# Zero fills spread over the stages, a root on VectorE, and a wider spread of the last scatters in a deformable convolution with experts

## The edit

It has four parts. (1) Stage one: normalizing, the table's stores and all that follows come one step later behind the statistics, blocks are loaded two steps ahead and not three, and one more step is run ahead of the loop. (2) The 40 zero fills of `usort`, which were issued two to a step of stage one from slot 0 on, are issued at slots of their own: the first buffer's 20 over slots 44 to 91, from the zeros in SBUF; the second's 20 over slots 96 to 162, from a block of zeros in HBM; each buffer's users wait for its own fills. (3) The power -0.5 of the second normalization, one operation on GpSimd at slot 9 of a super, becomes on VectorE, at slot 6, a shift, a subtraction from a constant, and three Newton steps of three operations, each waiting for the one before. (4) The sixteen tokens of group (24, 28) are scattered over slots 528 to 556, not 528 to 543, and the results of group (20, 24) are gathered over slots 570 to 589, not 570 to 585. The other tiles and results keep their slots.

```diff
--- before.py
+++ after.py
@@ -31,9 +31,9 @@
 
 
 A_STEPS = BLOCKS + 1
-SCALE, XNORM, TABLE, A_TURN, VERT, V_COPY, SHIFT, OFFS_ADD = 1, 1, 2, 2, 3, 4, 4, 5
+SCALE, XNORM, TABLE, A_TURN, VERT, V_COPY, SHIFT, OFFS_ADD = 1, 2, 3, 3, 4, 5, 5, 6
 A_LAST = OFFS_ADD + 1
-LOADED, AHEAD, PARTS = 5, 3, 4
+LOADED, AHEAD, PARTS = 5, 2, 4
 A_FIRST, A_END = 5 + A_LAST, BATCH * A_STEPS + A_LAST
 BLOCKS_AT = PARTS * (BATCH * A_STEPS + VERT - A_FIRST)
 NV = 3 * NOFF
@@ -41,11 +41,13 @@
 
 GROUPS = ((0, 4), (4, 8), (8, 12), (12, 16), (16, 20), (20, 24), (24, 28), (28, 31), (31, 32))
 STEPS = (3.55, 3.55, 3.55, 3.55, 3.55, 3.55, 2.2, 1.0, 1.0)
-COMB_STEPS = (2, 2, 2, 2, 2, 1, 1, 1, 1)
+COMB_STEPS = (2, 2, 2, 2, 2, 1.3, 1, 1, 1)
 COMB_LAGS = (13, 13, 13, 13, 13, 13, 7, 7, 7)
 SCATTERS = (24, 24, 24, 24, 24, 24, 24, 28, 20)
-SCATTER_STEPS = (2, 2, 2, 2, 2, 2, 1, 0.5, 0.5)
+SCATTER_STEPS = (2, 2, 2, 2, 2, 2, 1.9, 0.5, 0.5)
 SORT_IN = (0, 1, 0, 1, 0, 1, 0, 1, 0)
+
+FILL_FROM, FILL_STEPS = (44, 96), (2.5, 3.5)
 ROWS, TILE = P, 2 * P
 UR, KEPT = 12, 16
 NXIN, NACC, NYG, NW = 3, 4, 3, 2
@@ -54,10 +56,12 @@
 COLS, LEAD, MOST = 32, 16, 32
 
 
-X_LOAD, SUM0, SUM1, POW, NORM, TURN, LOGIT, TOP = -9, -3, 4, 9, 8, 9, 13, 14
+X_LOAD, SUM0, SUM1, ROOT, NORM, TURN, LOGIT, TOP = -9, -3, 4, 6, 8, 9, 13, 14
 HOT, COUNT, TW, STARTS, PLACE, POS = 15, 16, 16, 17, 18, 19
 LOAD, X_TURN, X_COPY, L1, PICK, GELU, L2, Y_COPY = -3, 0, 1, 2, 2, 3, 4, 4
 TOPS = 2 + 2 * BT + 1
+NEWTON = 3
+ROOT_OPS = 2 + 3 * NEWTON
 
 
 def tokens(g):
@@ -81,10 +85,10 @@
         for j in range(tiles(g)):
             x += STEPS[g] if j else 0
             tile_slot.append(int(x))
-        c = max(c + 1, int(x) + COMB_LAGS[g])
+        c = max(int(c) + 1, int(x) + COMB_LAGS[g])
         for n in range(tokens(g)):
             c += COMB_STEPS[g] if n else 0
-            comb_slot.append(c)
+            comb_slot.append(int(c))
     return scatter_slot, tile_slot, comb_slot
 
 
@@ -181,7 +185,8 @@
     plans = nc.dram_tensor("plans", [SUPERS, P, 2 * PLAN], fp32, kind="Internal").ap()
     sort_tiles = [max(tiles(g) for g in range(len(GROUPS)) if SORT_IN[g] == n) for n in range(2)]
     usort = [nc.dram_tensor(f"usort{n}", [sort_tiles[n] * TILE, C], fp32, kind="Internal").ap() for n in range(2)]
-    fills = [usort[n][j * TILE:(j + 1) * TILE, :] for n in range(2) for j in range(sort_tiles[n])]
+    zeros = nc.dram_tensor("zeros", [TILE, C], fp32, kind="Internal").ap()
+    fill_at = {FILL_FROM[n] + int(j * FILL_STEPS[n]): (n, j) for n in range(2) for j in range(sort_tiles[n])}
     ysort = [nc.dram_tensor(f"ysort{n}", [tiles(n) * TILE, C], fp32, kind="Internal").ap() for n in range(NG)]
     tables_v = [table.rearrange("(y x) (a c) -> y x a c", x=WIDE, a=2) for table in tables]
     x_blocks = x.rearrange("b (n r) w c -> (b n) (r w) c", r=2 * BT).rearrange("n (t p) c -> n p t c", p=P)
@@ -214,7 +219,7 @@
 
         stats, mv = sb("stats", [P, BT, 6]), sb("mv", [P, BT, 2])
         veps, rstd, mhalf = sb("veps", [P, BT]), sb("rstd", [P, BT]), sb("mhalf", [P, BT])
-        std = sb("std", [P, BT])
+        std, slope, half_bits = sb("std", [P, BT]), sb("slope", [P, BT]), sb("half_bits", [P, BT], i32)
         std1, mean = sb("std1", [P, KEPT, BT]), sb("mean", [P, KEPT, BT])
         logit, top8, topi = sb("logit", [P, BT, NE]), sb("top8", [P, BT, 8]), sb("topi", [P, BT, 8], u32)
         topf, gap, tnh = sb("topf", [P, COLS // 2, 2]), sb("gap", [P, COLS // 2]), sb("tnh", [P, COLS // 2])
@@ -264,8 +269,9 @@
 
         s_ident, s_first, s_const, s_wc, s_blocks = (sem(n) for n in ("s_ident", "s_first", "s_const", "s_wc", "s_blocks"))
         plan_out, plan_in = sem("plan_out"), [sem(f"plan_in{h}") for h in range(2)]
-        s_zero, s_border, s_row, s_edge, s_half, s_fill = (
-            sem(n) for n in ("s_zero", "s_border", "s_row", "s_edge", "s_half", "s_fill"))
+        s_zero, s_border, s_row, s_edge, s_half, s_zeros = (
+            sem(n) for n in ("s_zero", "s_border", "s_row", "s_edge", "s_half", "s_zeros"))
+        s_fill = [sem(f"s_fill{n}") for n in range(2)]
 
         a_x = [sem(f"a_x{r}") for r in range(XR)]
         a_tab = [sem(f"a_tab{r}") for r in range(XR)]
@@ -349,12 +355,11 @@
                 if i == 4:
                     sp.dma_start(wc_sb[:], wc).then_inc(s_wc, 16)
 
-            def fill(j):
-
-                if j < len(fills):
-                    if j == 0:
-                        sp.wait_ge(s_row, 3)
-                    sp.dma_start(fills[j].rearrange("(p a) c -> p (a c)", a=2), xin[:, NXIN - 1, :]).then_inc(s_fill, 16)
+            def fill(n, j):
+
+
+                src = xin[:, NXIN - 1, :] if n == 0 else zeros.rearrange("(p a) c -> p (a c)", a=2)
+                sp.dma_start(usort[n][j * TILE:(j + 1) * TILE, :].rearrange("(p a) c -> p (a c)", a=2), src).then_inc(s_fill[n], 16)
 
             def load_plan(s, h):
                 sp.dma_start(plan_st[:, h, :, :].rearrange("p q u -> p (q u)"), plans[s][:, h * PLAN:(h + 1) * PLAN]).then_inc(plan_in[h], 16)
@@ -380,10 +385,15 @@
                 if i is not None:
                     if part == 0:
                         stage_one(i)
-                        for j in (2 * (i - A_FIRST), 2 * (i - A_FIRST) + 1):
-                            fill(j)
                     if part == 2 and (hb := half_image(i - A_LAST)):
                         put_plan(hb)
+                if slot in fill_at:
+                    if slot == FILL_FROM[0]:
+                        sp.wait_ge(s_row, 3)
+                        sp.dma_start(zeros.rearrange("(p a) c -> p (a c)", a=2), xin[:, NXIN - 1, :]).then_inc(s_zeros, 16)
+                    if slot == FILL_FROM[1]:
+                        sp.wait_ge(s_zeros, 16)
+                    fill(*fill_at[slot])
                 if slot == BLOCKS_AT:
                     sp.wait_ge(a_vert, BATCH * A_STEPS)
                     sp.dma_start(blocks, wblk).then_inc(s_blocks, 16)
@@ -410,8 +420,8 @@
                 if (i := TILE_AT.get(slot - LOAD)) is not None:
                     gi = GROUP_OF_TILE[i]
                     j = i - FIRST_TILE[gi]
-                    if i == 0:
-                        sp.wait_ge(s_fill, 16 * len(fills))
+                    if j == 0 and gi < 2:
+                        sp.wait_ge(s_fill[gi], 16 * sort_tiles[gi])
                     if j == 0:
                         for s in range(*GROUPS[gi]):
                             sp.wait_ge(scattered[s % UR], 128 * (s // UR + 1))
@@ -439,9 +449,6 @@
             pool.wait_ge(s_border, 16 * 4 * BATCH)
 
             for slot in range(END):
-                if (s := super_at(slot, POW)) is not None:
-                    pool.wait_ge(eps_done, s + 1)
-                    pool.tensor_tensor(out=rstd[:], in0=veps[:], in1=mhalf[:], op=ALU.pow).then_inc(rstd_done, 1)
                 if slot < SLOTS:
                     s, p = divmod(slot, PAIRS)
                     at(pool, stt, 6 * (slot - GP) + 6)
@@ -463,7 +470,8 @@
                     col = 2 * (n - BT * GROUPS[gi][0])
                     if col == 0:
                         pool.wait_ge(pos_done, gi + 1)
-                        pool.wait_ge(s_fill, 16 * len(fills))
+                        if gi < 2:
+                            pool.wait_ge(s_fill[gi], 16 * sort_tiles[gi])
                         before = [h for h in range(gi) if SORT_IN[h] == SORT_IN[gi]]
                         if before:
                             pool.wait_ge(x_tr, FIRST_TILE[before[-1] + 1])
@@ -728,6 +736,24 @@
                     dve.wait_ge(agg, BT * (s + 1))
                     dve.tensor_scalar(veps[:], mv[:, :, 1], 1e-5, None, ALU.add).then_inc(eps_done, 1)
 
+            def root(s):
+
+                k = [ROOT_OPS * s]
+
+                def link(ins):
+                    k[0] += 1
+                    ins.then_inc(rstd_done, 1)
+                    dve.wait_ge(rstd_done, k[0])
+
+                dve.wait_ge(eps_done, s + 1)
+                link(dve.tensor_scalar(half_bits[:], veps[:].bitcast(i32), 1, None, ALU.logical_shift_right))
+                link(dve.tensor_scalar(rstd[:].bitcast(i32), half_bits[:], -1.0, float(0x5f3759df), ALU.mult, ALU.add))
+                for _ in range(NEWTON):
+                    link(dve.tensor_tensor(slope[:], rstd[:], rstd[:], ALU.mult))
+                    link(dve.scalar_tensor_tensor(out=slope[:], in0=slope[:], scalar=-0.5, in1=veps[:], op0=ALU.mult, op1=ALU.mult))
+                    link(dve.scalar_tensor_tensor(out=rstd[:], in0=slope[:], scalar=1.5, in1=rstd[:], op0=ALU.add, op1=ALU.mult))
+                assert k[0] == ROOT_OPS * (s + 1)
+
             def top_two(s):
 
                 gi = GROUP_OF_SUPER[s]
@@ -822,8 +848,9 @@
                             dve.wait_ge(comb, 2 * n + 1)
                         dve.scalar_tensor_tensor(out=acc[:, n % NACC, :], in0=yg[:, n % NYG, kk, :], scalar=tw[:, gi % NG, t, kk:kk + 1],
```

(3 more changed lines are left out.)

## What the kernel has to compute

```python
x = x + dcnv2(ln(x, 1e-6), kernel, bias, offset_kernel, offset_bias)
#   off  = conv3x3(ln(x), offset_kernel) + offset_bias      27 values a pixel: 9 (y, x) shifts, 9 masks
#   bil  = sigmoid(mask) * bilinear sample of the padded ln(x) at the shifted place, for 9 taps, 4 corners each
#   out  = einsum('bhwc,cf->bhwf', bil as 9*256 channels, kernel) + bias
t = tokens of x                                            # 16384 x 256
n = ln(t, 1e-5)
logits = n @ router_w.T; the two best experts, weights renormalized to sum 1
t = t + n + sum over the two: weight * (gelu(n @ w1[e] + b1[e]) @ w2[e] + b2[e])
```

## Baseline

| | |
|---|---|
| time, median of 3 (lowest to highest) | 2541.29 us (2536.61 to 2545.01) |
| profiled execution, its own time / its span | 2538.45 us / 2536.6 us |
| TensorE clock granted, mean | 0.974 |
| TensorE matmul busy | 2315.0 us, 91% |
| VectorE busy | 1913.8 us, 75% |
| ScalarE busy | 1548.6 us, 61% |
| GpSimd busy | 1718.9 us, 68% |
| DMA, mean rate | 343 GB/s, 869.60 MB |
| gathers' queue, share of 16 DMA engines | 71.4% |
| queue of SyncE's transfers | 22.5% |

### One profiled run, no edit

One profiled execution on the slowest core, in us unless ns is written; L12 is line 12 of the kernel. 1 busy time (PEld: TensorE's weight loads), 2 busy tenths in 40 slices (PEclk: granted clock), 3 DMA queues, 4 the chain that ended last, 5 costly groups with the idle time before them and its releaser, 6 DMA issues.

```text
span 2536.6 us, 48627 instructions
## 1 busy us (share of the span) xinstructions
PE 2315.0 (91%) x14358; PEld 2073.4 (82%) x14358; DVE 1913.8 (75%) x5552; ACT 1548.6 (61%) x3744; POOL 1718.9 (68%) x1735
## 2 busy tenths in 40 slices
PE   6799998968999999899999999999989998899895
PEld 6788897856888888888888887888888887788795
DVE  4788898868787789778887888777967887676343
ACT  4554554535666676567766676666656765566464
POOL 1665764777557777777777777777777777755545
PEclk9899999989999999999999999999999999999998
DMA  9999999989999999999999999999999998997566
GB/s 313 362 394 396 394 406 366 310 324 349 341 323 353 375 385 367 341 356 396 376 342 355 382 377 347 345 375 378 351 348 359 388 371 299 337 339 232 174 204 181
DMA packets 369424, 869.60 MB, mean 343 GB/s; under 512 B 49160, under 2 KB 178440, under 8 KB 368912
## 3 DMA queue, kind: packets, MB, share of 16 engines
q0 software_dynamic: 190464, 671.20, 71.4%
q1 hardware_dynamic: 177440, 193.70, 22.5%
q10 hardware_dynamic: 1264, 1.59, 0.2%
HBM read 724.43 MB, written 141.90 MB: 342 GB/s over the span
## 4 chain that ended last, share of the span: by engine, by line
PE 35%; DMA 23%; DVE 15%; POOL 12%; issue 7%; ACT 5%; ACTq 1%; SPq 1%; POOLq 0%; DVEq 0%
DMA arena<-corner_table,plan_st 15%; PE psum L942 12%; POOL arena L454 8%; PE psum L1030 7%; PE psum L986 6%; DVE psum L861 5%; DMA xin<-usort 5%; DVE arena L861 5%; PE psum L1014 3%; POOL usort L471 2%; DMA yg<-ysort,pos 2%; PE psum L1004 2%; POOL yg L485 1%; DMA plan_st<-plans 1%; PE psum L911 1%
## 5 line engine op out<-in xcount | busy, mean ns | idle before, releaser
L454 POOL DMA_INDIRECT arena<-corner_table,plan_st x1152 | 1143.2, 992 | 501.6 <-issue 243.4
L942 PE MATMUL psum<-wc_sb,bt 128*128 128x256 f32 x4608 | 1110.7, 384 | 29.9 <-ACT bt L558 29.7
L861 DVE SCALAR_TENSOR_TENSOR psum<-arena,plan_st,psum 128x256 f32<-128x256 f32 x1788 | 742.2, 483 | 305.8 <-ACT psum L553 303.6
L942 PEld LDWEIGHTS psum<-wc_sb,bt 128*128 128x128 f32 x4608 | 850.6, 193 | 130.5 <-ACT bt L558 31.6
L553 ACT ACTIVATE psum<-arena,plan_st 128x256 f32<-128x256 f32 x894 | 400.6, 474 | 239.4 <-DMA arena<-corner_table,plan_st 198.4
L558 ACT ACTIVATE bt<-psum 128x512 f32<-128x512 f32 x576 | 338.8, 588 | 192.8 <-PE psum L1014 191.3
L1014 PE MATMUL psum<-ident,arena 128*128 128x128 f32 x2304 | 355.4, 278 | 90.5 <-DVE arena L861 45.0
L1014 PEld LDWEIGHTS psum<-ident,arena 128*128 128x128 f32 x2304 | 285.6, 143 | 173.0 <-DVE arena L861 66.8
L861 DVE SCALAR_TENSOR_TENSOR arena<-arena,plan_st,psum 128x256 f32<-128x256 f32 x894 | 386.8, 474 | 0.0
L861 DVE SCALAR_TENSOR_TENSOR arena<-arena,plan_st 128x256 f32<-128x256 f32 x774 | 316.5, 478 | 88.4 <-ACT arena L553 87.8
L485 POOL DMA_INDIRECT yg<-ysort,pos x256 | 248.0, 969 | 133.1 <-issue 75.2
(11 more groups left out here) (108 smaller groups left out, 1917.3 us busy)
## 6 DMA issues: line engine op xcount, KB each, us to landing
xin<-usort SPq DMA_DIRECT2D x164, 256.0 KB
ysort<-tile_buf SPq DMA_DIRECT2D x164, 256.0 KB
arena<-in_x SPq DMA_DIRECT2D x64, 512.0 KB, 11.9
corner_table<-arena SPq DMA_DIRECT2D x128, 256.0 KB, 7.3
arena<-corner_table,plan_st POOLq DMA_INDIRECT x1152, 7.4
out<-acc SPq DMA_DIRECT2D x128, 128.0 KB, 5.4
usort<-xin SPq DMA_DIRECT2D x40, 256.0 KB, 14.7
experts<-in_wblk SPq DMA_DIRECT2D x1, 4108.0 KB, 15.8
```

What stands on the lines that cost most here:

```text
L454: pool.indirect_dma_start(ring[r], None, tables[s // BLOCKS], bass.IndirectOffsetOnAxis(ap=plan_st[:, v // HU, CORNERS, v % HU:v % HU + 1] ...
L861: dve.scalar_tensor_tensor(out=dst, in0=ring[(2 * slot + t) % RING][:, q * C:(q + 1) * C], scalar=plan_st[:, v // HU, q, v % HU:v % HU + 1 ...
L942: ins = pe.matmul(psum[:, h, t * C:(t + 1) * C], bt[:, q % 2, n:n + P], wc_sb[:, w:w + C], start=False, stop=k9 == TAPS - 1 and k == KC - ...
```

## Timing with the edit

Run time went down by 1.5%.

The changed kernel takes 2502.49 us (2495.87 to 2506.05) against 2540.49 us for the kernel before beside it: ratio 0.9847, 95% interval 0.982 to 0.9873. That is 38 us less, where 9 us less was forecast and 2516 us was the lower end of the range. Run again later it gave 0.987 (0.9854 to 0.9885).

The account below looks back on a forecast made before the run. The prediction took the kernel to be held by its transfers, with TensorE beside them and slack on GpSimd. Fills -6, root +3, stage one -3 and scatters -3 summed to -9 us: 2532 us, range 2516 to 2547.

Parts of the forecast that it names:

- The root: Second normalization's power: 33 + 21 us off GpSimd, which has slack, 60 us onto VectorE, a fifth free: +3 us.
- The fills: 20 of 40 zero fills moved behind the first scatter: 13 us less early, 7 us back, net -6 us.
- The last scatters and results: Spreading them takes GpSimd's double load from slots 528 to 543, about 1 MB into the emptier tail: -3 us.
- Stage one's normalization: Normalizing a step later removes ScalarE's 31.7 us of waits for the scale, mostly hidden behind transfers: -3 us.
- The other side: VectorE's 60 us show a quarter (+15 us), late fills collide with the expert weights' load: 2552 us; chance of slower 0.16.

## Looking back

### Why the prediction was wrong, and what the runs showed in its place

**The main cause.** The changed kernel is 38 us faster. The largest piece is that it relieves GpSimd, which I took for an engine with slack: moving 32 small operations off it won 12 us, and I had counted 3 us lost. Taking zero fills out of the transfers' fullest stretch is worth 7 us; stage one's later normalization is worth 9 us beside the other parts, for a reason that stays open. Each gather, scatter or result is one indirect transfer that takes GpSimd 0.94 to 1.0 us and a further 0.3 us until the next. The profile counts only the first as busy, hence 68%. In the loop's 72-slot period there are 144 gathers, 32 scatters and 32 gathers of results: 208 x 1.27 us = 264 us, of the 271 us that slots 252 to 324 took before (269 us in the changed kernel). The four powers of that period came on top, 0.96 us each. That GpSimd's time sets much of the pace was shown directly: three more powers a super on it, 90 in all, that wait for nothing and that nobody waits for, put the changed kernel from 2499 to 2548 us, half of their own time of 94 us.

The Trainium skill, in Perfetto Trace Analysis, section What "DMA-bound" means, names this as a bound of its own: a kernel can be held by the sequencer of the engine that issues transfers, whose track is then solid with them, and what the track shows is the making of descriptors and not the movement of data. The timelines here agree where transfers stand 0.30 us apart with no longer wait between them; that GpSimd's 1 us is the making of descriptors, no trace here shows.

**The root.** I held that moving the second normalization's power from GpSimd to eleven small operations on VectorE would cost 3 us: GpSimd had slack, so its relief was put at nothing. This step failed, and in its sign. With that part alone the kernel took 2521.92 us, ratio 0.9954 (0.9936 to 0.9971), 12 us less. I had the sizes nearly right: the rows gave 54 us off GpSimd and 60 us onto VectorE, and VectorE did become 58 us busier. What was wrong was the weight of each side. By busy time GpSimd looked freer (68% of the span against 75% on VectorE), and it was the fuller one. The row of the gathers on the page of the kernel before had the answer:

```profile
L454 POOL DMA_INDIRECT arena<-corner_table,plan_st x1152 | 1143.2, 992 | 501.6 <-issue 243.4
```

Of the 501.6 us idle before them, 243.4 us are "issue": 810 gaps of 0.30 us, which belong to the transfers and are no slack.

**The fills.** I held that 20 of 40 zero fills of 256 KB, moved behind the first scatter, would save 13 us early and give 7 us back. Alone they gave ratio 0.9974 (0.9961 to 0.9988), 7 us less: the net was right. In the trace 15.5 us were won by slot 96 and only 2 given back by slot 130; one trace has too much error to say that the halves of the sum were right as well.

**The last scatters and results.** I held that spreading them would save 3 us, and the timed ratio alone was 0.9985 (0.9967 to 1.0002), 4 us, not distinct from nothing. The sum is right by accident. At slots 528 to 543 two gathers and two scatters a slot took GpSimd 5.17 us where a slot is 3.8 us, and spreading the scatters won 13 to 19 us by the traces. Then 9 to 10 us were lost behind the convolution, where the last results, moved from slots 570 to 585 to slots 570 to 589, came between the next group's scatters on GpSimd; in the kernel with this part alone VectorE waited up to 9.7 us for them, and TensorE stood still for 8.5 us until VectorE had copied the next weights. I had not thought of this cost at all. With the results put back and the scatters left spread the changed kernel took 2493.42 us, ratio 0.9838 (0.9822 to 0.9855), and from the convolution's last multiply to the end 203.3 us, not 211 to 212 us.

**Stage one's normalization.** I held that normalizing one step later would save 3 us. Alone it gave 1.0005 (0.9993 to 1.0018), nothing; taken out of the whole it cost 9 us (0.9907 against 0.987, with intervals that do not overlap). Both figures stand: the part is worth something only beside the others. The reason is not settled. A wait of ScalarE of 32 to 39 us goes with it in either company. On the kernel before, ScalarE then waited longer for gathers to land (87.4 us against 76.1 us) and for TensorE (45.5 us against 28.5 us) instead, so something else held those slots; what does so, and why it no longer does beside the other parts, is not shown.

**The other side.** I had put the danger at 2552 us, by VectorE's added time and by fills that collide with the load of the expert weights. With the other parts as forecast these terms come to 2550 us, and either way the case lay above the range that I gave. Neither was seen: the kernel with the fills alone kept a lead of 13.5 us at slot 130, behind that load, and the 58 us on VectorE were more than paid for.

**The sum.** I forecast -9 us as -6 fills, +3 root, -3 stage, -3 scatters. Measured, the stage by taking it out and the others alone, they are -7, -12, -9 and -4 us, 32 us of the 34 us that the whole gained when run again beside them. Added up by parts, 23 us were missed, of which 15 are the root and 6 the stage.

### What to carry to other kernels

Before an engine is called slack, count its instructions in one period of the loop and add the gap behind each; an issuing engine with 68% busy time can be full. Look where a queue has the most in one slot, and at which other engine waits in order behind it: spreading a burst on a full queue won 13 us or more here, and putting a late item into another burst on the same queue gave 9 to 10 us back. Two parts that each do little or nothing alone may still be worth time together, so a part is judged by taking it out of the whole as well as by trying it alone.

### What the runs showed of the hardware

- A 128x4 power on GpSimd took 1.05 us, as long as the issue of an indirect transfer (1.0 us); between transfers it put off the next by 0.96 us. On VectorE the eleven small operations of the root took 58 us / 32 = 1.8 us a super; one multiplication of 128x4 took 162 ns (median).
- Around slots 528 to 543, where GpSimd issued four transfers a slot, the DMA engines fell to 0.88 and 301 GB/s and the granted clock of TensorE to 0.91, from 0.99 to 1.00 in most of the loop; with the scatters spread they stood at 0.98, 350 GB/s and 0.95.
- A share of the DMA engines near 0.99 did not mean that the transfers alone held the kernel: between 1000 and 1500 us it read 0.99 and 364 GB/s before, 1.00 and 370 GB/s after; and three more powers a super on GpSimd, which move no data, slowed the changed kernel by 49 us, with 0.98 and 359 GB/s between 1050 and 1500 us.
